# One AdaLN block with attention and 64 experts: who subtracts the low halves of the expert weights

**Profile.** How to read it: one execution, slowest core, us unless ns; L and a number is a source line. 1 busy time by engine, 2 the same in 40 slices (tenths; PEclk the granted TensorE clock), 3 DMA queues, 4 the chain that set the end, 5 groups by cost and what they waited for, 6 DMA issues and landing times.

```text
span 176.5 us, 3278 instructions; the slowest of 8 cores (173.4 to 176.5 us)
## 1 busy us (share of the span) xinstructions
PE 155.4 (88%) x952; PEld 140.3 (80%) x952; DVE 108.6 (62%) x224; ACT 94.9 (54%) x166; POOL 87.6 (50%) x60
## 2 busy tenths in 40 slices
PE   6319999999999999999999939999987988859992
PEld 6309988788898889988988929999986877749992
DVE  0064254696136620775241486999999999998352
ACT  0131367665747663677541535999977666603450
POOL 1011038536797999956894192004564444454440
PEclk9955799999999999999999999999999999996999
DMA  1999999960033070079980699992299920000000
GB/s 16 42 339 358 317 317 346 341 235 4 0 74 163 4 240 29 0 263 276 328 351 8 205 296 309 311 401 89 73 369 270 284 83 0 0 0 4 0 0 30
DMA packets 5744, 29.89 MB, mean 169 GB/s; under 512 B 736, under 2 KB 1248, under 8 KB 3168
## 3 DMA queue, kind: packets, MB, share of 16 engines
q1 hardware_dynamic: 5728, 29.69, 52.8%
HBM read 29.56 MB, written 0.13 MB: 168 GB/s over the span
## 4 chain that ended last, share of the span: by engine, by line
PE 63%; DVE 14%; issue 8%; DMA 5%; ACT 5%; POOL 2%; SPq 0%; DVEq 0%; ACTq 0%; POOLq 0%
DMA wmod_scale_a<-scale_a 5%; PE bank L1063 4%; PE bank L893 4%; PE bank L1072 4%; PE bank L1064 4%; PE bank L845 4%; DVE we_lo L762 4%; PE bank L810 4%; PE bank L812 3%; PE bank L811 3%; PE bank L1083 3%; PE bank L913 3%; PE bank L919 3%; PE bank L912 3%; PE bank L861 3%
## 5 line engine op out<-in xcount | busy, mean ns | idle before, releaser
L346 POOL TENSOR_TENSOR we_lo<-raw,we_hi 128x768 fp32r<-128x768 f32 x24 | 45.8, 1922 | 40.0 <-ACT we_hi L459 40.0
L459 ACT ACTIVATE we_hi<-raw 128x768 fp32r<-128x768 f32 x48 | 37.5, 846 | 1.3 <-PE bank L967 1.3
L762 DVE TENSOR_TENSOR we_lo<-raw,we_hi 128x768 fp32r<-128x768 f32 x24 | 32.8, 1368 | 0.0
L1063 PE MATMUL bank<-we_hi,h_hi 128*128 128x384 f32 x64 | 23.2, 362 | 1.7 <-ACT h_hi L527 1.7
L1064 PE MATMUL bank<-we_lo,h_hi 128*128 128x384 f32 x64 | 21.8, 340 | 0.0
L325 POOL TENSOR_TENSOR probs<-probs,row_inv 128x512 f32<-128x512 f32 x16 | 16.5, 1041 | 10.2 <-DVE row_inv L605 10.1
L538 ACT ACTIVATE ht_hi<-bank 128x384 fp32r<-128x384 f32 x16 | 7.9, 494 | 21.7 <-PE bank L1083 21.7
L1072 PE MATMUL bank<-we_hi,h_lo 128*128 128x384 f32 x64 | 16.6, 342 | 0.0
L775 DVE SCALAR_TENSOR_TENSOR hidden<-bank,kept,silu_g 128x96 f32<-128x96 f32 x64 | 15.7, 305 | 1.4 <-ACT silu_g L546 1.4
L609 DVE TENSOR_TENSOR pt_lo<-bank,pt_hi 128x512 fp32r<-128x512 f32 x16 | 10.7, 687 | 7.6 <-ACT pt_hi L422 7.6
L414 ACT ACTIVATE probs<-bank,neg_max 128x512 f32<-128x512 f32 x16 | 11.0, 688 | 7.5 <-DVE neg_max L600 7.5
(11 more groups left out here) (124 smaller groups left out, 328.6 us busy)
## 6 DMA issues: line engine op xcount, KB each, us to landing
raw<-experts SPq DMA_DIRECT2D x16, 1152.0 KB, 11.7
wqk<-wqk SPq DMA_DIRECT2D x8, 512.0 KB, 10.3
wvo<-wvo SPq DMA_DIRECT2D x4, 1024.0 KB, 11.7
wmod_b<-wmod SPq DMA_DIRECT2D x1, 768.0 KB, 9.0
x_rest<-x SPq DMA_DIRECT2D x1, 384.0 KB, 9.7
wmod_scale_a<-scale_a SPq DMA_DIRECT2D x1, 256.0 KB, 9.1
wmod_shift_a<-wmod SPq DMA_DIRECT2D x1, 256.0 KB, 9.4
wmod_gate_a<-wmod SPq DMA_DIRECT2D x1, 256.0 KB, 7.1
```

What stands on the lines that cost most here:

```text
L346: nc.gpsimd.tensor_tensor(we_lo[n % SPLIT][:, part, :], raw[raw_place(n)][:, part, :], we_hi[n % SPLIT][:, part, :].bitcast(F32), ALU.subt ...
L459: nc.scalar.activation(we_hi[n % SPLIT][:, part, :], raw[raw_place(n)][:, part, :], ACT.Copy).then_inc(we_hi_done[part], 1)
L762: nc.vector.tensor_tensor(we_lo[n % SPLIT][:, part, :], raw[raw_place(n)][:, part, :], we_hi[n % SPLIT][:, part, :].bitcast(F32), ALU.subt ...
L1063: nc.tensor.matmul(bank_cols, h2_hi[:, c, :], we_hi[n % SPLIT][:, part, cols], start=(c == 0), stop=False)
```

**Starting point.**

- time, median of 3 (lowest to highest): 177.79 us (176.71 to 177.82)
- span of the profiled execution, slowest core: 176.5 us (the eight cores: 173.4 to 176.5); its own separate time is not given
- PE busy: 155.4 us, 88%
- VectorE (DVE) busy: 108.6 us, 62%
- ScalarE (ACT) busy: 94.9 us, 54%
- GpSimd (POOL) busy: 87.6 us, 50%
- L346, GpSimd `we_lo` 128x768 x24: 45.8 us, mean 1922 ns
- L762, VectorE `we_lo` 128x768 x24: 32.8 us, mean 1368 ns
- L459, ScalarE `we_hi` 128x768 x48: 37.5 us, mean 846 ns
- L775, VectorE `hidden` 128x96 x64: 15.7 us, mean 305 ns (four in a row take 0.98 us)
- L781, VectorE `ht_lo` 128x384: 0.54 us in the timeline
- L729, VectorE copy of 128x256: 0.41 us in the timeline
- L587, VectorE copy of 128x8 (`cols_b`): 0.15 us in the timeline

**Computes.**

```python
h = _layernorm(x) * (1 + ca) + sa                 # ca, sa, ... from silu(c) @ wmod
x = x + ga * attention(h, Wqkv, Wout)             # 2 x 512 tokens, dim 256, 16 heads of 128
h = _layernorm(x) * (1 + cb) + sb
# experts: 64 of width 96, the 8 best of each token
routing_weights, selected = jax.lax.top_k(h @ gate_w, 8)
routing_weights = softmax(routing_weights)
out = sum over the selected e of routing_weights[e] * ((silu(h @ gate_proj_w[e]) * (h @ up_proj_w[e])) @ down_proj_w[e])
x = x + gb * out
```

**Modification.** VectorE takes over GpSimd's part in group 3 (all three parts) and the down parts of groups 4 to 15: 15 subtractions of 128 x 768 move. VectorE then makes 39 of the 48 low halves, GpSimd the 9 of groups 0 to 2, during the attention. Group 3's gate and up come ahead of the first weighting of hidden, its down part in step 2; the down part of group n comes at the end of step n.

```diff
+POOLED = SPLIT - 1
...
         def wait_lo(eng, n, part):
 
-            if n < SPLIT:
+            if n < POOLED:
                 eng.wait_ge(early_lo_done[part], n + 1)
             else:
-                eng.wait_ge(late_lo_done[part], n - SPLIT + 1)
+                eng.wait_ge(late_lo_done[part], n - POOLED + 1)
...
             layernorm_rstd(KT, KT + 1, 3)
-            for part in range(PARTS):
-                low(SPLIT - 1, part, early_lo_done)
-            for n in range(SPLIT, EG):
-                low(n, DOWN, late_lo_done)
...
             for n in range(EG + LAG_T):
                 if 1 <= n <= EG:
                     weigh(n - 1)
-                if SPLIT <= n + SPLIT - 1 < EG:
-                    low(n + SPLIT - 1, GATE)
+                if n + POOLED < EG:
+                    low(n + POOLED, GATE)
                 if n >= LAG_T:
                     ht_low(n - LAG_T)
-                if SPLIT <= n + SPLIT - 1 < EG:
-                    low(n + SPLIT - 1, UP)
+                if n + POOLED < EG:
+                    low(n + POOLED, UP)
+                if n == POOLED - 1:
+                    low(POOLED, DOWN)
+                if POOLED < n < EG:
+                    low(n, DOWN)
                 if EG // 2 <= n < EG // 2 + CLAMP_STEPS:
                     clamp_gate(1, n - EG // 2)
```

More of the change, by code:

```diff
@@ L341, in output_low, with low @@
                 nc.gpsimd.tensor_tensor(wo_lo[g % 2], wo_of(g), wo_hi[g % 2].bitcast(F32), ALU.subtract).then_inc(wo_lo_done, 1)
-            def low(n, part, done):
+            def low(n, part):
                 pool.wait_ge(we_hi_done[part], n + 1)
                 nc.gpsimd.tensor_tensor(we_lo[n % SPLIT][:, part, :], raw[raw_place(n)][:, part, :],
-                                        we_hi[n % SPLIT][:, part, :].bitcast(F32), ALU.subtract).then_inc(done[part], 1)
+                                        we_hi[n % SPLIT][:, part, :].bitcast(F32), ALU.subtract).then_inc(early_lo_done[part], 1)
             def layernorm_rstd(t0, t1, norms):
@@ L374, in _ @@
                 for part in range(PARTS):
-                    low(g - 2, part, early_lo_done)
+                    low(g - 2, part)
                 if g == HG - 1:
@@ L380, in _ @@
                 scale_output(g)
-            low(2, GATE, early_lo_done)
-            low(2, UP, early_lo_done)
+            low(2, GATE)
+            low(2, UP)
             output_low(HG - 1)
-            low(2, DOWN, early_lo_done)
+            low(2, DOWN)
             layernorm_rstd(KT, KT + 1, 3)
-            for part in range(PARTS):
-                low(SPLIT - 1, part, early_lo_done)
-            for n in range(SPLIT, EG):
-                low(n, DOWN, late_lo_done)
         @block.scalar
```

**Effect.** Faster: a run takes 3.6% less time than it did.

The changed kernel takes 171.12 us (median of 4, 170.36 to 172.24). The kernel before, in the same comparison, takes 177.81 us. The ratio is 0.964, with a 95% interval of 0.959 to 0.970: 6.3 us faster, give or take a microsecond. In some executions of any kernel the cores of one die show a lower granted clock and take some per cent longer: such executions (one of the four of the kernel before, 189.32 us) don't count in the ratios, and the profile of one is read on the other die. The profiled execution took 172.24 us, and its slowest core, core 7, spans 170.7 us (all cores: 166.0 to 170.7).

The account below looks back on a forecast made before the run. The prediction took VectorE to set the pace where the change acts, held up by GpSimd subtractions. Passage -2.7, loop -3.0 and two early low halves +0.3 sum to -5.4 us: 177.8 becomes 172.4, range 170.3 to 175.5 us.

Parts of the forecast that it names:

- The mechanism: VectorE and GpSimd subtractions hold each other up: VectorE's low half takes 0.94 us alone, 2.57 us beside a GpSimd one.
- VectorE sets the pace, before and after: Expert loop: VectorE idles almost nowhere from its weighting of hidden at 110.48 us to that at 160.12; TensorE waits for hidden.
- The passage, -2.7 us: Before the first expert matmul: without group 3's GpSimd subtractions, normalising falls from 1.82 to 0.4 us, cols_b 1.50 to 0.2.
- +0.3 for two low halves ahead of the first weighting: Before the first weighting of hidden: two low halves that VectorE now makes there may cost 0.3 us.
- The loop, -3.0 us: Between those two weightings: VectorE's work takes 46.6 us against 49.64, less although it grows, because the holding up ends.
- The tail stays: Behind the last weighting: VectorE has 2.2 us per group for TensorE's 3.5, so no change there.
- The way to a slower kernel: Expert loop: down low half, queued before the next weighting, waits for ScalarE, then TensorE; 1 us idle in nine groups, 181 us.

**Why the prediction was right.**

In short: 172.4 us was forecast, with 170.3 to 175.5, and 171.12 us measured. The mechanism was right, and one term of the sum was mis-sized: the end of the kernel was put at no gain and gained 1.2 us. That the total came out so near has some luck in it, because on the typical core the loop gained 0.5 us less than forecast and made up for a part of it.

- **The main cause.** The time fell because GpSimd no longer holds VectorE up. A GpSimd subtraction that reads SBUF and a VectorE subtraction with both inputs in SBUF do not run side by side: such a VectorE subtraction takes 0.94 us alone and up to 2.57 us beside one of GpSimd. In the changed kernel with 12 unused GpSimd subtractions put back, VectorE's work and order left as they are, the time went from 171.1 to 183.0 us; with memsets in their place, which keep GpSimd as long at work but read nothing, it was 170.5 us. Against the kernel before, each measured together with it, the ratios are 0.964, 1.033 and 0.961. In the passage two VectorE instructions with one tensor input, in SBUF, were held up too; why those, no run shows.
- **VectorE sets the pace, before and after: right.** It was said to stand idle almost nowhere between the first and the thirteenth weighting of hidden. It doesn't in either kernel (32.00 of 32 us busy from 110 to 142 us after the change). With the 15 subtractions made by no engine the stretch between those weightings fell from 46.5 to 37.9 us, the sum of VectorE's remaining work there, and the time was 164.5 us. TensorE then had no gap either, so it is close behind: VectorE waited for it at the end, where the last stretch took 14.4 us instead of 12.0.
- **The passage, -2.7 us, with +0.3 for two low halves ahead of the first weighting: right.** From the layernorm's statistics to the first weighting it took 10.58 us before (11.46 on three cores) and 8.05 after. Normalising fell from 1.82 to 0.41 us and the four columns of cols_b from 1.50 to 0.17, where 0.4 and 0.2 were forecast. With the 15 subtractions made by no engine it took 7.75 us, so the two low halves cost 0.3. With only group 3's three subtractions moved to VectorE it was 8.05 us too, at a time of 175.97 us.
- **The loop, -3.0 us: right on the core it was reckoned for.** VectorE's 34 low halves, 12 groups of weightings, 11 ht_lo and the gate's clamping were put at 46.6 us, and took 46.5 on every core. On the slowest core of before the stretch was 49.64 us, so it fell by 3.1 there; over the eight cores the median was 49.0, so the typical fall was 2.5. The added work is real: 10 more low halves in this stretch are 8.7 us. The holding up that ended was larger, 49.64 - 37.9 = 11.7 us, the 37.9 being what the stretch took without the added work and without the holding up.
- **"The tail stays": this term was mis-sized.** It was put at 0 and measured -1.2 us: from the thirteenth weighting to the last product 13.2 us before (median), 12.0 after. The forecast reasoned that VectorE has 2.2 us of work per group there for TensorE's 3.5, and left out the clock. Before, VectorE's last clamping step, held up to 2.04 us, and a low half held up to 2.21 us ahead of it made TensorE wait 2.2 us in one piece, up to 158.25 us on the slowest core. On six of eight cores the granted clock fell behind that pause, to 0.88 on average from 152 to 166 us (part of it at 1.2 instead of 2.4 GHz). The two cores that kept 1.00 needed 11.7 us for the same work. The changed kernel, at full clock, needs 12.0. That the clock is the cause is read from comparing cores; no run set it by itself.
- **The way to a slower kernel, a ring through ScalarE's high half of the down weights: small.** It was feared to leave VectorE idle 1 us in each of nine groups. In the changed kernel VectorE waits for that high half once, 0.6 us, near the end. It showed once more where TensorE had been slowed by its clock: with only the 12 down subtractions of groups 4 to 15 moved to VectorE, and group 3's left on GpSimd, VectorE waited 0.59 us on one core, and the time was 175.0 us where 173.3 was expected of it. Part of that distance stays open.

Added up over the typical core: -2.5 in the passage, -2.5 in the loop, -1.2 in the tail, which is -6.2 us; the ratio of 0.964 stands for 6.3 us on the slowest cores.

**What to carry to other kernels.**

Work given to GpSimd is not free when VectorE is the engine that sets the pace: a subtraction of 128x768 there took 1.84 us of GpSimd and up to 1.6 us of VectorE's time (1.07 us on average where 12 unused ones were added), when VectorE makes the same thing itself in 0.87 us. Look in VectorE's timeline for instructions of one shape with two durations, and for tiny ones that last over 1 us, before deciding who does what. And sum the busy time of the engine that sets the pace with the undisturbed durations: here that sum held to a tenth, both with the added work (46.6 us, 46.5 measured) and without it (37.9, 37.9 measured).

**What the runs showed of the hardware.**

- An instruction on four columns of 128 partitions, cols_b, lasted 1.50 us beside a GpSimd subtraction and 0.17 us without. It ended at 105.17 us, and GpSimd's second subtraction, by an estimate from three in 5.40 us since 101.53, at 105.13. So the price of a hold is the rest of the other instruction, not a share of one's own size.
- GpSimd's memsets of 128x1024 (0.95 us each) cost VectorE nothing; its subtractions of 128x768 cost 1.07 us each in the same places.
- A pause of TensorE of 2.2 us was followed by a lower granted clock on six of eight cores and not on the other two, in one and the same execution of the kernel before, and the last stretch was 13.2 against 11.7 us. With only group 3's subtractions moved, the clock fell behind that pause on one core of eight (13.16 against 11.7 us), and that core was the slowest.
